# A transformer layer on 8 cores: attention probabilities of three of four groups transposed by VectorE and transfers instead of TensorE

## The chip, the cores and the metric

One Trainium2 chip, 8 of its cores. Every core runs the same program on an eighth of the batch, and the cores exchange nothing. The metric is the device time of the slowest core in microseconds. It was 199.68 us before the change (median of 3 runs, 199.65 to 200.12).

## The reference

`x` is 64 x 128 x 384 and `adj` 64 x 128 x 128, in fp32. One layer with 8 heads of 48, a feed-forward width of 1536, and a last normalization around the whole:

```python
q, k, v = split_heads(x @ wq + bq), split_heads(x @ wk + bk), split_heads(x @ wv + bv)
scores = jnp.einsum('bhqd,bhkd->bhqk', q, k) * scaling + attn_bias[:, None, :, :]
attn = jax.nn.softmax(scores, axis=-1)
ctx = jnp.einsum('bhij,bhjd->bhid', attn, v)          # then heads joined
y = _rmsnorm(x + ctx @ wo + bo, alpha1, gamma1)
ff = jax.nn.silu(y @ w1 + b1) @ w2 + b2
out = _layernorm(x + _rmsnorm(y + ff, alpha2, gamma2))
```

`attn_bias` is `adj`, one 128 x 128 matrix for each batch element, shared by its heads.

## The kernel before, in words

A core has 8 batch elements of 128 tokens. An element is a tile; two tiles make a group, so there are four groups (0 to 3) of two tiles (0 and 1). TensorE multiplies in fp32r: each large operand is split into a high and a low part, and each product is three matmuls (`product`, L470 to L481). The splits of weights, of `xT`, of the context, of x1 and of the hidden layer are work for ScalarE (high parts), VectorE and GpSimd (low parts).

The path of one tile through attention, with the lines: scores of 8 heads into two PSUM banks (`scores`, L556); VectorE adds the adjacency of the tile into `probs`, half the heads at a time (`add_adj`, L844), and takes the row maximum (`maximum`, L852); ScalarE does the exponentials and their sums, a head at a time (L695); VectorE normalizes (`normalize_probs`, L866 to L870). Then the probabilities, which have queries on partitions, must have keys there for the context product: TensorE transposes each head's 128 x 128 block by a matmul with the identity, 8 for a tile (`transpose_probs`, L574), into two PSUM banks; ScalarE copies one bank into `probsT` (L707) and VectorE the other (L861). The context product takes `v` as its weights and `probsT` as the moving operand (`context_step`, L585). The context is split (L716, L874), two small transfers bring the heads 6 and 7 to their place (`move_context`, L406), and the output projection, the residual and the first RMS norm make x1 (L882 to L894), whose transpose and split (L617, L733, L898) feed the feed-forward block (`ffn_up` L620, `silu_parts` L735, `hidden` L903, `ffn_down` L637). The feed-forward block of a group starts when both its x1 tiles are transposed and split. For group 0 it also waits for all low parts of w1 and w2, since the hidden layer lies over the stage of the weights.

`probs` and `probsT` each have one buffer for all tiles. So the addition of the next tile waits until TensorE has read `probs` (`pt_done`), and the copies into `probsT` wait until the context product of the tile before has read it (`ctx_done`).

Each engine runs a list written out by hand: `SYNC_ORDER` (all transfers, on one queue), `TENSOR_ORDER` (with the PSUM banks of each step after the @), `SCALAR_ORDER`, `VECTOR_ORDER`, `GPSIMD_ORDER`. An entry is step.group:numbers. An engine does its list in order, so a step that waits holds up all that stand behind it. `w_hi.0:n` and `w_lo.0:n` are the splits of nine late weight pieces: 0 to 2 wo, 3 to 5 w1, 6 to 8 w2. Attention of groups 1 to 3 is interleaved with work of other groups: up to the first up-projection (64.2 us) TensorE does all Q, K and nearly all V products and the attention of groups 0 and 1; attention of groups 2 and 3 lies among the feed-forward blocks of groups 0 to 2. VectorE's list of the stretch ahead of the first up-projection ends so:

```python
    norm.1:0-1 v.1:0 ctxT_lo.0:1 w_hi.0:7 v.1:1 probsT.1:0 add_adj.1:2-3 max.1:2-3 residual1.0:0 xT_split.3:0 norm.1:2
    residual1.0:1 norm.1:3 w_lo.0:5 ctxT_lo.1:0 x1_scaled.0:0-1 x1.0:0 w_lo.0:6 x1.0:1 probsT.1:1 w_lo.0:8
    x1T_lo.0:0-1 add_adj.2:0 max.2:0 add_adj.2:1 hidden.0:0 max.2:1 hidden_hi.0:0 hidden.0:1 v.2:0 hidden_hi.0:1 v.2:1
```

Of the kernel before, what the change touches and what calls it, by code (L numbers as in the profile page):

```python
# [10 lines left out]
AX_X = mybir.AxisListType.X  # L11

CORES = 8
# [27 lines left out]
    context.0:0@1 qk.2:1-3@2,5,4 probsT.0:1@6,0 scores.1:0-1@3,2,1,5 context.0:1@0 qk.2:4@6 attention_out.0:0@3
    v.1:1@2 probsT.1:0@4,6 v.2:0-1@7,0 qk.2:5@4 context.1:0@2 attention_out.0:1@6 qk.3:0-3@1,5,4,3 probsT.1:1@6,1
    v.3:0@5 qk.3:4-5@2,4 x1T.0:0-1@3,2 scores.2:0@1,6 context.1:1@4 up.0:0-3@3,2,1,6 attention_out.1:0@3 up.0:4-5@2,1
    scores.2:1@7,0 up.0:6-7@6,2 probsT.2:0@1,6 up.0:8-10@4,3,1 attention_out.1:1@2 up.0:11@7 v.3:1@4 context.2:0@0
    scores.3:0@3,6 probsT.2:1@2,1 down.0:0@0 down.0:1-5 down.0:6@7 x1T.1:0-1@3,6 down.0:7-11 up.1:0-5@1,3,6,0,7,1
# [22 lines left out]
    hidden.0:2-3 hidden_hi.0:2-3 residual1.1:0 norm.2:0-1 ctxT_lo.1:1 hidden.0:4 hidden_hi.0:4 hidden.0:5-6
    hidden_hi.0:5-6 add_adj.2:2-3 max.2:2-3 hidden.0:7 probsT.2:0 hidden.0:8-9 x1_scaled.1:0 hidden_hi.0:7-8
    residual1.1:1 norm.2:2-3 ctxT_lo.2:0 hidden.0:10 x1_scaled.1:1 hidden_hi.0:9 hidden_lo.0:8 hidden_hi.0:10  # L70
    hidden_lo.0:9 hidden.0:11 hidden_lo.0:10 hidden_hi.0:11 add_adj.3:0 max.3:0 add_adj.3:1 max.3:1 probsT.2:1
    x1.1:0-1 x1T_lo.1:0-1 y2.0:0 norm.3:0 z.0:0 y2.0:1 norm.3:1 z.0:1 hidden.1:0 out.0:0 hidden.1:1-2 hidden_hi.1:0-2
# [1059 lines left out]
```

## Time and profile before

| | |
|---|---|
| median of 3 runs | 199.68 us (199.65 to 200.12) |
| the profiled execution's own time | 199.85 us |
| its span on the slowest core (core 4) | 198.0 us |
| spans of the 8 cores | 195.3 to 198.0 us |
| mean granted TensorE clock, by core | 0.988 to 0.995 of full speed |
| busy: TensorE matmul, VectorE, ScalarE, GpSimd | 186.3, 147.9, 109.6, 75.6 us |

The span runs from the core's first instruction to its last; the 1.85 us between it and the time lie around the program. All stretches are counted from the start of the span. PE is TensorE's matmuls, PEld its weight loads, which overlap them; DVE is VectorE, ACT ScalarE, POOL GpSimd, SP the queue that issues the transfers. Durations of neighbours on one engine overlap, so a group's mean is a little more than the time from one start to the next. In the chain, a piece is the time that it adds to the end, not the time that its instructions take. L numbers are lines of the kernel.

### The profile page before, as it was taken

Reading aid. Unit: us, or ns where it says so; the run is one execution under the profiler, and the core shown is the slowest. Engines: PE = TensorE matmul, PEld = TensorE weight load, DVE = VectorE, ACT = ScalarE, POOL = GpSimd, SP = SyncE. Lnnn points to the kernel's source line nnn. Section 1 sums busy time; section 2 is a strip of 40 time slices with the busy share of each in tenths; the row PEclk is TensorE's granted clock in tenths of the full one; section 3 lists DMA queues with packets and bytes.
Section 4 is the critical chain, followed back from the end, with each engine's and each line's share of the span. In section 5 each row is a group of like instructions: output and inputs, shape, how many; then the busy total and the mean of one; then the engine's idle time right before and its main releaser. Section 6 shows DMA issues by size and latency. Waiting matters only on the chain.

```text
span 198.0 us, 3965 instructions; the slowest of 8 cores (195.3 to 198.0 us)
## 1 busy us (share of the span) xinstructions
PE 186.3 (94%) x1450; PEld 180.5 (91%) x1450; DVE 147.9 (75%) x320; ACT 109.6 (55%) x319; POOL 75.6 (38%) x84
## 2 busy tenths in 40 slices
PE   7699989999999999999999999999999999999960
PEld 6689979999999999999999999999999899999950
DVE  1283599899999779979685987489787652799454
ACT  3263588984964698945454564827377014863110
POOL 2000012305343374215257480614983520674651
PEclk9999999999999999999999999999999999999997
DMA  5966995476840202400001230000201400002202
GB/s 109 244 194 179 225 297 168 110 239 193 302 135 1 79 3 38 129 23 1 0 2 45 69 140 12 0 20 3 81 20 40 122 3 0 3 0 79 79 0 79
DMA packets 9843, 17.17 MB, mean 87 GB/s; under 512 B 1248, under 2 KB 7648, under 8 KB 9824
## 3 DMA queue, kind: packets, MB, share of 16 engines
q1 hardware_dynamic: 9824, 16.92, 29.4%
q8 instruction: 11, 0.18, 0.4%
q14 instruction: 8, 0.07, 0.1%
HBM read 13.77 MB, written 1.57 MB: 77 GB/s over the span
## 4 chain that ended last, share of the span: by engine, by line
PE 81%; DMA 7%; DVE 3%; ACT 2%; SPq 2%; POOL 2%; issue 1%; POOLq 0%; ACTq 0%
PE psum L474 67%; PE psum L594 4%; DMA stage<-watt_in 4%; PE psum L581 3%; PE psum L571 3%; DMA xT<-xT_in 3%; PE psum L523 2%; PE psum L617 1%; ACT qkT L689 1%; POOL hT_lo L1037 1%; SPq L401 1%; DVE probs L868 1%; DVE xT_lo L798 0%; DVE y L970 0%; ACT w_hi L675 0%
## 5 line engine op out<-in xcount | busy, mean ns | idle before, releaser
L1037 POOL TENSOR_TENSOR hT_lo<-hT,hT_hi 128x256 fp32r<-128x256 f32 x36 | 29.8, 837 | 43.1 <-DVE hT_hi L914 43.1
L474 PE MATMUL psum<-x1T_hi,w_hi 128*128 128x256 f32 x162 | 45.9, 284 | 0.0
L474 PE MATMUL psum<-x1T_lo,w_hi 128*128 128x256 f32 x162 | 45.3, 280 | 0.0
L474 PE MATMUL psum<-x1T_hi,w_lo 128*128 128x256 f32 x162 | 45.3, 280 | 0.0
L743 ACT ACTIVATE half_z<-psum,cols_scaled 128x256 f32<-128x256 f32 x48 | 22.5, 469 | 24.7 <-PE psum L474 11.7
L906 DVE SCALAR_TENSOR_TENSOR hT<-hT,half_z 128x256 f32<-128x256 f32 x48 | 24.5, 523 | 11.7 <-ACT hT L747 11.2
L474 PE MATMUL psum<-w_hi,hT_hi 128*128 128x384 f32 x96 | 32.8, 342 | 0.4 <-POOL hT_lo L1037 0.4
L474 PE MATMUL psum<-w_hi,hT_lo 128*128 128x384 f32 x96 | 32.3, 337 | 0.0
L474 PE MATMUL psum<-w_lo,hT_hi 128*128 128x384 f32 x96 | 32.3, 337 | 0.0
L474 PEld LDWEIGHTS psum<-x1T_hi,w_hi 128*128 128x128 f32 x162 | 30.4, 188 | 0.5 <-issue 0.3
L474 PEld LDWEIGHTS psum<-x1T_hi,w_lo 128*128 128x128 f32 x162 | 30.5, 188 | 0.0
L474 PEld LDWEIGHTS psum<-x1T_lo,w_hi 128*128 128x128 f32 x162 | 30.4, 188 | 0.0
L695 ACT ACTIVATE probs<-probs,neg_max 128x128 f32<-128x128 f32 x64 | 24.8, 389 | 5.2 <-DVE neg_max L852 5.2
L747 ACT ACTIVATE hT<-half_z 128x256 f32<-128x256 f32 x48 | 20.1, 418 | 1.5
L1047 POOL TENSOR_TENSOR rstd<-mean_square,minus_half 128x1 f32<-128x1 f32 x16 | 11.8, 752 | 22.3 <-ACT psum L758 14.6
L1003 POOL TENSOR_TENSOR w_lo<-stage,w_hi 128x384 fp32r<-128x384 f32 (+1 forms) x3 | 5.5, 1855 | 35.2 <-DVE w_hi L803 35.2
L474 PEld LDWEIGHTS psum<-w_hi,hT_hi 128*128 128x128 f32 x96 | 18.1, 188 | 0.9 <-issue 0.7
L474 PEld LDWEIGHTS psum<-w_lo,hT_hi 128*128 128x128 f32 x96 | 18.1, 189 | 0.0
L474 PEld LDWEIGHTS psum<-w_hi,hT_lo 128*128 128x128 f32 x96 | 18.1, 188 | 0.0
L808 DVE TENSOR_TENSOR w_lo<-stage,w_hi 128x1536 fp32r<-128x1536 f32 (+2 forms) x12 | 13.6, 1151 | 2.4 <-ACT w_hi L765 2.4
L675 ACT CAST w_hi<-stage 128x384 fp32r<-128x384 f32 (+2 forms) x12 | 11.5, 967 | 6.7 <-DMA stage<-w_in 3.4
L914 DVE CAST hT_hi<-hT 128x256 fp32r<-128x256 f32 x48 | 14.3, 320 | 0.7 <-PE psum L474 0.4
(104 smaller groups left out, 393.6 us busy)
## 6 DMA issues: line engine op xcount, KB each, us to landing
stage<-w_in SPq DMA_DIRECT2D x6, 768.0 KB, 9.1
stage<-watt_in SPq DMA_DIRECT2D x8, 192.0 KB, 6.3
x<-x_in SPq DMA_DIRECT2D x4, 384.0 KB, 3.5
x_gamma<-x_in SPq DMA_DIRECT2D x4, 384.0 KB, 3.6
out<-y SPq DMA_DIRECT2D x8, 192.0 KB, 1.9
xT<-xT_in SPq DMA_DIRECT2D x3, 384.0 KB, 5.1
rows<-rows_in SPq DMA_DIRECT2D x1, 960.0 KB, 7.4
stage<-watt_in SPq DMA_DIRECT2D x2, 384.0 KB, 7.6
```

Of the source, the lines that this page charges most:

```text
L474: done = nc.tensor.matmul(out, left[a](step), right[b](step), start=first and n == 0 and m == 0, stop=last and n == len(steps) - 1 and m == 2,
L571: done = nc.tensor.matmul(bank("scores", g, t, odd)[:, tokens(c)], q, k, start=True, stop=True)
L594: done = nc.tensor.matmul(bank("context", g, t)[64 * odd : 64 * (odd + 1), tokens(c)], v[:, t, h, :], probsT[:, odd * HALF + c, :], start= ...
L675: nc.scalar.copy(w_hi[:, unit, at], stage[:, unit % STAGES, at]).then_inc(hi_done[name, k].sem, 1)
L695: done = nc.scalar.activation(probs[:, j, :], probs[:, j, :], ACT.Exp, bias=neg_max[:, j : j + 1], accum_out=exp_sum[:, j : j + 1])
L743: nc.scalar.activation(half_z[:, f % RING, :], bank("up", g, f)[:, 0:NT], ACT.Identity, bias=cols_scaled[:, KD + f : KD + f + 1], scale=0. ...
L747: nc.scalar.activation(hT[:, f % RING, :], half_z[:, f % RING, :], ACT.Tanh).then_inc(tanh_done.sem, 1)
L808: nc.vector.tensor_tensor(w_lo[:, unit, at], stage[:, unit % STAGES, at], plain(w_hi[:, unit, at]), ALU.subtract).then_inc(lo_done[name, k ...
L906: nc.vector.scalar_tensor_tensor(hT[:, f % RING, :], hT[:, f % RING, :], 1.0, half_z[:, f % RING, :], ALU.add, ALU.mult).then_inc(hT_done. ...
L914: nc.vector.tensor_copy(hT_hi[:, f, :], hT[:, f % RING, :]).then_inc(hT_hi_done.sem, 1)
L1037: nc.gpsimd.tensor_tensor(hT_lo[:, f, :], hT[:, f % RING, :], plain(hT_hi[:, f, :]), ALU.subtract).then_inc(hT_lo_by_pool.sem, 1)
L1047: nc.gpsimd.tensor_tensor(rstd[:, norm, t : t + 1], mean_square[:, norm, t : t + 1], minus_half[:, :], ALU.pow).then_inc(rstd_done.sem, 1)
```

## The change

For groups 1 to 3 (`TURNED`) the transposes on TensorE and the two copies out of PSUM go. In their place:

- `xT` of these groups is laid out on the host in key order: position 4r + j of a tile holds token 32j + r. K, Q and V are computed in that order; the evacuation of Q and K reads PSUM at a step of four and writes the natural order again, V stays in key order.
- `probs` is held as quarter, head, 32 keys, so that additions, maxima, exponentials and normalization go through runs of 32.
- After the normalization VectorE transposes each 32 x 32 block in place, two instructions of 128 x 512 for a tile (`turn_probs`).
- Four transfers for a tile move the 32 partitions of one quarter of the queries each, all keys and heads, to the 128 key partitions of `probsT` (`cross_probs`): 32 partitions of 4 KB to 128 partitions of 1 KB, on SP's queue. They wait for the turns and for the context product that read `probsT` last.
- The context product of these groups waits for the transfers, and so does the addition of the next tile, which waited for TensorE's transposes. Its moving operand is read in four runs of 32.

Group 0 keeps the transposes on TensorE, with `probsT` in the new layout. All five orders are written anew.

```diff
 SYNC_ORDER = """
-    adj.0:0 wo.0:0 xT.1:0 rows.0:0 ident.0:0 heads.0:0-1 wo.0:2 xT.2:0 wo.0:1 w1.0:1 w1.0:0 w1.0:2 adj.1:0 heads.1:0-1
-    x1.0:0 ctx.0:0-1 xT.3:0 w2.0:1-2 ctx.0:2-3 rows.0:1 w2.0:0 adj.2:0 heads.2:0-1 ctx.1:0-1 x1.1:0 ctx.1:2-3
...
+    wo.0:2 adj.0:0 xT.1:0 rows.0:0 wo.0:0 ident.0:0 heads.0:0-1 wo.0:1 xT.2:0 w1.0:0 w1.0:2 xT.3:0 heads.1:0-1 w2.0:2
+    adj.1:0 x1.0:0 w1.0:1 w2.0:0 ctx.0:0-1 w2.0:1 cross.1:0 ctx.0:2-3 rows.0:1 heads.2:0-1 cross.1:1 adj.2:0 ctx.1:0-1
+    x1.1:0 ctx.1:2 heads.3:0 ctx.1:3 cross.2:0 heads.3:1 x_gamma2.0:0 adj.3:0 ctx.2:0-1 cross.2:1 cross.3:0 x1.2:0
+    ctx.2:2-3 out.0:0 x_gamma2.1:0 out.0:1 cross.3:1 ctx.3:0-1 x1.3:0 ctx.3:2-3 out.1:0-1 x_gamma2.2:0 x_gamma2.3:0
 TENSOR_ORDER = """
...
+    v.0:0-1@0,1 qk.1:0@2 scores.0:0-1@3,4,5,6 qk.1:1-5@7,0,2,3,4 probsT.0:0@7,0 qk.2:0-3@2,3,4,1 scores.1:0@5,2
+    probsT.0:1@6,7 context.0:0@0 qk.2:4@5 v.1:0-1@2,7 context.0:1@6 v.2:0-1@0,3 qk.2:5@4 attention_out.0:0@2
+    scores.1:1@7,1 qk.3:0-2@5,4,6 attention_out.0:1@7 qk.3:3@5 context.1:0@1 qk.3:4@4 scores.2:0@6,2 qk.3:5@7
+    x1T.0:0-1@5,4 v.3:0@7 context.1:1@1 up.0:0-1@5,4 attention_out.1:0@6 scores.2:1@5,2 up.0:2-8@0,4,3,1,0,4,3
+    attention_out.1:1@1 up.0:9-11@0,4,5 down.0:0@3 down.0:1-3 context.2:0@6 scores.3:0@0,2 down.0:4-5 down.0:6@4
...
+    down.1:2-5 down.1:6@0 down.1:7 x1T.2:0@2 down.1:8 x1T.2:1@7 down.1:9-11 up.2:0-6@3,1,4,6,2,5,7 attention_out.3:0@0
+    up.2:7-8@3,1 context.3:1@4 up.2:9@6 down.2:0@2 down.2:1 up.2:10-11@5,7 down.2:2-3 attention_out.3:1@3 down.2:4-5
...
 VECTOR_ORDER = """
...
+    xT_split.1:0 w_hi.0:0 v.0:0 add_adj.0:0 max.0:0 add_adj.0:1 max.0:1 xT_split.2:0 norm.0:0-1 w_lo.0:2 v.0:1
+    add_adj.0:2 max.0:2 add_adj.0:3 max.0:3 w_lo.0:3 norm.0:2-3 probsT.0:0 add_adj.1:0-1 probsT.0:1 max.1:0-1
+    ctxT_lo.0:0 w_lo.0:8 norm.1:0-1 v.1:0 turn.1:0-1 v.1:1 w_lo.0:6 xT_split.3:0 w_hi.0:7 ctxT_lo.0:1 add_adj.1:2-3
+    max.1:2-3 residual1.0:0 w_lo.0:4 norm.1:2-3 residual1.0:1 turn.1:2-3 x1_scaled.0:0-1 x1.0:0-1 w_lo.0:5 ctxT_lo.1:0
+    x1T_lo.0:0-1 add_adj.2:0 max.2:0 add_adj.2:1 v.2:0 max.2:1 hidden.0:0-1 hidden_hi.0:0-1 v.2:1 ctxT_lo.1:1 norm.2:0
...
+    QUARTERS = 4
+    TURNED = range(1, G)
...
-        probsT = sb("probsT", [P, HEADS, P])
+        probsT = sb("probsT", [P, QUARTERS, HEADS, P // QUARTERS])
...
+        def probs_of(g, heads=slice(0, HEADS)):
+
+            if g in TURNED:
+                quarters = probs[:, :, :].rearrange("p h n -> p (h n)").rearrange("p (j h r) -> p j h r", j=QUARTERS, h=HEADS)
+                return by_heads(quarters[:, :, heads, :])
+            return in_quarters(probs[:, heads, :])
...
+        def probs_read(g, t):
+
+            if g in TURNED:
+                return crossed.sem, crossed.at(g - TURNED[0], 16 * QUARTERS * (t + 1))
+            return pt_done.sem, pt_done.at(g, t + 1)
...
+            def cross_probs(g, t):
+
+                sp.wait_ge(turned.sem, turned.at(g - TURNED[0], 2 * (t + 1)))
+                if t > 0:
+                    sp.wait_ge(ctx_done.sem, ctx_done.at(g, t))
+                else:
+                    sp.wait_ge(ctx_done.sem, ctx_done.at(g - 1, TILES))
+                size = P // QUARTERS
+                for i in range(QUARTERS):
+                    sp.dma_start(probsT[:, i, :, :], probs[i * size : (i + 1) * size, :, :]).then_inc(crossed.sem, 16)
...
             def context_step(g, t):
...
+                if g in TURNED:
+                    pe.wait_ge(*probs_read(g, t))
...
-                        v[:, t, h, :], probsT[:, odd * HALF + c, :], start=True, stop=True,
+                        v[:, t, h, :], probsT[:, :, odd * HALF + c, :], start=True, stop=True,
...
-                nc.scalar.activation(qkT[:, g % 2, n, :], bank("qk", g, n)[:, 0:NT], ACT.Identity, bias=bias, scale=scale).then_inc(qk_evacuated.sem, 1)
+                tile, out = bank("qk", g, n)[:, 0:NT], qkT[:, g % 2, n, :]
+                if g in TURNED:
+                    tile = tile.rearrange("p (t r j) -> p t j r", t=TILES, j=QUARTERS)
+                    out = out.rearrange("p (t j r) -> p t j r", t=TILES, j=QUARTERS)
+                nc.scalar.activation(out, tile, ACT.Identity, bias=bias, scale=scale).then_inc(qk_evacuated.sem, 1)
...
                 if t > 0:
-                    dve.wait_ge(pt_done.sem, pt_done.at(g, t))
+                    dve.wait_ge(*probs_read(g, t - 1))
                 elif g > 0:
-                    dve.wait_ge(pt_done.sem, pt_done.at(g - 1, TILES))
+                    dve.wait_ge(*probs_read(g - 1, TILES - 1))
...
+            def turn_probs(g, n):
+
+                t, half = divmod(n, 2)
+                dve.wait_ge(probs_done.sem, probs_done.at(g, 2 * (t + 1)))
+                part = probs[:, half * HALF : (half + 1) * HALF, :].rearrange("p h n -> p (h n)")
+                nc.vector.transpose(part, part).then_inc(turned.sem, 1)
...
+    turned = np.arange(G) % (G // CORES) >= 1
+    key_order = [32 * j + r for r in range(32) for j in range(4)]
+    x_by_key = x.reshape(G, TILES, N, D).copy()
+    x_by_key[turned] = x_by_key[turned][:, :, key_order]
```

## Rows read from the trace of the kernel before

**Rows 1.** The page's head: the span, and each engine's busy time and its share.

```profile
span 198.0 us, 3965 instructions; the slowest of 8 cores (195.3 to 198.0 us)
...
PE 186.3 (94%) x1450; PEld 180.5 (91%) x1450; DVE 147.9 (75%) x320; ACT 109.6 (55%) x319; POOL 75.6 (38%) x84
```

**Rows 2.** By stretch: us; busy PE, PEld, DVE, ACT, POOL; clock; DMA share, GB/s.

```profile
28.00:64.20 36.20, 36.18 (x327) 34.45 (x327) 34.29 (x55) 27.54 (x81) 11.32 (x8) 1.00 0.56 171
64.20:191.20 127.00, 126.56 (x949) 123.87 (x947) 96.40 (x228) 68.06 (x201) 61.36 (x69) 1.00 0.13 39
...
190.00:198.00 8.00, 1.20 (x7) 0.88 (x6) 4.41 (x12) 0.58 (x2) 1.78 (x3) 0.83 0.13 49
```

**Rows 3.** The chain in order of time: start us, us, what.

```profile
44.62 0.87 PE psum L581 x8
...
63.23 1.02 PE psum L594 x16
64.25 8.12 PE psum L474 x63
...
86.17 1.02 PE psum L581 x8
...
136.98 0.87 PE psum L581 x8
```

**Rows 4.** VectorE's groups by shape: count | busy us, mean ns | idle before.

```profile
L906 DVE SCALAR_TENSOR_TENSOR hT<-hT,half_z 128x256 f32<-128x256 f32 x48 | 24.5, 523 | 11.7 <-ACT hT L747 11.2
L914 DVE CAST hT_hi<-hT 128x256 fp32r<-128x256 f32 x48 | 14.3, 320 | 0.7 <-PE psum L474 0.4
...
L861 DVE COPY probsT<-psum 128x512 f32<-128x512 f32 x8 | 5.5, 684 | 0.4 <-PE psum L581 0.3
```

**Rows 5.** VectorE's timeline ahead of the feed-forward block: start us, us, instruction [idle before].

```profile
45.94 0.96 DVE L803 CAST w_hi<-stage 128x1536 fp32r<-128x1536 f32 x1 [0.49 <-DMA stage<-w_in]
46.81 0.55 DVE L827 TENSOR_TENSOR v<-psum,rows 128x384 f32<-128x384 f32 x1
...
49.08 1.27 DVE L852 TENSOR_REDUCE neg_max<-probs 128x4 f32<-128x512 f32 x2
...
50.73 0.55 DVE L796 CAST xT_hi<-xT 128x768 fp32r<-128x768 f32 x1
51.31 0.96 DVE L798 TENSOR_TENSOR xT_lo<-xT,xT_hi 128x768 fp32r<-128x768 f32 x1
...
54.28 1.75 DVE L808 TENSOR_TENSOR w_lo<-stage,w_hi 128x1536 fp32r<-128x1536 f32 x1
55.94 0.69 DVE L874 TENSOR_TENSOR ctxT<-psum,ctxT 128x512 fp32r<-128x512 f32 x1
...
62.47 1.01 DVE L898 TENSOR_TENSOR x1T_lo<-psum,x1T_hi 128x384 fp32r<-128x384 f32 x2
```

**Rows 6.** ScalarE's groups by shape, the same columns.

```profile
L675 ACT CAST w_hi<-stage 128x1536 fp32r<-128x1536 f32 x5 | 7.4, 1477 | 3.4 <-DMA stage<-w_in 3.4
L689 ACT ACTIVATE qkT<-psum,cols 128x256 f32<-128x256 f32 x12 | 5.6, 470 | 0.8 <-PE psum L474 0.6
...
L707 ACT COPY probsT<-psum 128x512 f32<-128x512 f32 x8 | 4.6, 580 | 1.2 <-PE psum L581 1.2
```

**Rows 7.** SP's timeline: start us, us that the issues hold the queue.

```profile
53.36 1.27 SPq L401 DMA_DIRECT2D qkT_last<-qkT  x2
```

**Rows 8.** Transfers by kind: count, KB each, median us from issue to landing.

```profile
stage<-w_in SPq DMA_DIRECT2D x6, 768.0 KB, 9.1
...
qkT_last<-qkT SPq DMA_DIRECT2D x8, 96.0 KB, 2.8
ctxT<-ctxT SPq DMA_DIRECT2D x16, 48.0 KB, 2.2
```

More of the change, by code:

```diff
@@ L11 @@
 AX_X = mybir.AxisListType.X
+AX_XY = mybir.AxisListType.XY
 CORES = 8
@@ L41 @@
[L41 to L45, printed above, removed]
@@ new lines @@
+    scores.3:1@4,2 v.3:1@3 up.1:4-10@5,6,0,5,6,0,7 down.1:0@5 up.1:11@3 down.1:1 attention_out.2:1@6 context.3:0@4
+    down.1:2-5 down.1:6@0 down.1:7 x1T.2:0@2 down.1:8 x1T.2:1@7 down.1:9-11 up.2:0-6@3,1,4,6,2,5,7 attention_out.3:0@0
+    up.2:7-8@3,1 context.3:1@4 up.2:9@6 down.2:0@2 down.2:1 up.2:10-11@5,7 down.2:2-3 attention_out.3:1@3 down.2:4-5
+    down.2:6@4 down.2:7 x1T.3:0-1@1,6 down.2:8-9 up.3:0@5 down.2:10 up.3:1@7 down.2:11 up.3:2-8@0,3,1,6,2,5,7
+    down.3:0@0 up.3:9-11@3,1,6 down.3:1-5 down.3:6@2 down.3:7-11
@@ L68 @@
[L68 to L72, printed above, removed]
@@ new lines @@
+    y2.0:1 add_adj.3:0-1 max.3:0-1 hidden.1:0-2 z.0:1 norm.3:0-1 hidden_hi.1:0-1 turn.3:0-1 ctxT_lo.2:1 hidden.1:3
+    hidden_hi.1:2 hidden.1:4 hidden_hi.1:3-4 hidden.1:5 v.3:0 hidden_hi.1:5 hidden.1:6 v.3:1 hidden.1:7
+    hidden_hi.1:6-7 add_adj.3:2-3 max.3:2 hidden.1:8-9 hidden_hi.1:8-9 hidden_lo.1:8-9 hidden.1:10 residual1.2:0
+    hidden_hi.1:10 residual1.2:1 hidden.1:11 hidden_hi.1:11 ctxT_lo.3:0 max.3:3 hidden_lo.1:10 out.0:0-1 x1_scaled.2:0
+    norm.3:2 x1.2:0 x1_scaled.2:1 x1.2:1 norm.3:3 y2.1:0 x1T_lo.2:0-1 turn.3:2-3 y2.1:1 z.1:0 hidden.2:0-1
@@ new lines @@
+    hidden_hi.2:0-1 hidden.2:2 z.1:1 hidden.2:3 hidden_hi.2:2 hidden.2:4 hidden_hi.2:3-4 hidden.2:5-6 hidden_hi.2:5-6
+    ctxT_lo.3:1 hidden.2:7-8 hidden_hi.2:7-8 hidden.2:9 hidden_lo.2:8 hidden_hi.2:9 hidden_lo.2:9 hidden.2:10
+    hidden_hi.2:10 hidden.2:11 out.1:0 hidden_hi.2:11 hidden_lo.2:10 residual1.3:0-1 x1_scaled.3:0 out.1:1
+    x1_scaled.3:1 x1.3:0-1 x1T_lo.3:0-1 y2.2:0 z.2:0 hidden.3:0-1 hidden_hi.3:0 y2.2:1 hidden_hi.3:1 hidden.3:2-3
+    hidden_hi.3:2-3 hidden.3:4 hidden_hi.3:4 hidden.3:5-6 hidden_hi.3:5-6 hidden.3:7-8 hidden_hi.3:7 hidden.3:9
@@ L84 @@
+    hidden_hi.3:8-9 hidden_lo.3:8-9 hidden.3:10 out.2:0 hidden_hi.3:10 hidden.3:11 hidden_hi.3:11 hidden_lo.3:10 z.2:1
+    out.2:1 last.3:1 y2.3:0 z.3:0 y2.3:1 z.3:1 out.3:0-1
 """
 GPSIMD_ORDER = """
-    w_lo.0:0-1 add_bo.0:0 w_lo.0:7 rstd1.0:0-1 x1_b2.0:0-1 hidden_lo.0:0-1 add_bo.1:0 hidden_lo.0:2-6 rstd1.1:0
-    hidden_lo.0:7 rstd1.1:1 hidden_lo.0:11 add_gamma2.0:0 rstd2.0:0 x1_b2.1:0 rstd3.0:0 rstd2.0:1 rstd3.0:1
-    hidden_lo.1:0-1 x1_b2.1:1 hidden_lo.1:2-6 add_bo.2:0 hidden_lo.1:7 hidden_lo.1:11 add_gamma2.1:0 rstd1.2:0-1
@@ L840, in add_adj @@
                 if t > 0:
-                    dve.wait_ge(pt_done.sem, pt_done.at(g, t))
+                    dve.wait_ge(*probs_read(g, t - 1))
                 elif g > 0:
-                    dve.wait_ge(pt_done.sem, pt_done.at(g - 1, TILES))
+                    dve.wait_ge(*probs_read(g - 1, TILES - 1))
+                size = P // QUARTERS
                 nc.vector.tensor_tensor(
-                    probs[:, heads, :], heads_of(bank("scores", g, t, half)),
-                    adj[:, t : t + 1, :].to_broadcast([P, HALF, P]), ALU.add,
+                    probs_of(g, heads), in_quarters(heads_of(bank("scores", g, t, half))),
+                    adj[:, t, :].rearrange("p (j r) -> p j r", j=QUARTERS).unsqueeze(1).to_broadcast([P, HALF, QUARTERS, size]), ALU.add,
                 ).then_inc(scores_biased.sem, 1)
```

82 lines of the change are left out of this document (37 added, 45 removed).

## The prediction

> **What bounds the kernel now.** I read four views, from coarse to fine. The page's head comes first: TensorE is busy 186.3 of 198.0 us, VectorE 147.9, ScalarE 109.6 [rows 1]. A mean says nothing about stages, so the busy time by stretch comes next. From 28 us to the start of the feed-forward block at 64.2 us TensorE is busy for 36.18 of 36.20 us, and from there to its last matmul for 126.56 of 127.0; the granted clock is 1.00 (2.4 GHz) in both [rows 2]. In the last stretch, 190 to 198 us, it works for 1.20 of 8 us [rows 2]; by difference the rest of its idle time lies in the first 28 us. So work taken off TensorE counts in full, as long as another engine does not end the stretch instead. The same rows say where that is near: VectorE is busy for 34.29 of 36.20 us in the first stretch (95%), but for 96.40 of 127.0 (76%) in the second. The chain in order of time, third, prices what is removed, and VectorE's own timeline, fourth, shows how close it runs to TensorE just before the feed-forward block.
>
> **TensorE: what goes.** Six of eight tiles lose their eight transposes. In the chain five of these six blocks last 0.87 us and one, the second of group 2, 1.02 [rows 3], 5.37 us together: 1.74 in the first stretch (group 1), 3.63 in the second (groups 2 and 3). The context matmuls stay, 1.02 us for a block of 16 [rows 3]. They now read each head's probabilities as four runs of 32; no row shows such a read. I take the same time, the nearest row being the same matmuls with one run; a tenth more (an estimate) would be 0.6 us in all.
>
> **VectorE: what comes.** Each of the six tiles loses one copy of 128x512 out of PSUM (0.684 us) and gains two transposes in place of 128x512 [rows 4]. No row shows that operation. Bounds: a cast without a second operand takes 0.320 us for 256 elements, twice that for 512 as a run of two, so 0.64 at the most by that row and perhaps 0.45 in one piece; the dearest row for each element, 0.523 us for 256, gives 1.05 [rows 4]. The nearest in width and type is the 128x512 copy: 0.68 alone, and in a pair, where ends overlap, 1.27 for both, 0.64 each, as two reductions of that shape show [rows 4, 5]. I take 0.64. A tile then costs VectorE 1.28 - 0.68 = 0.6 us more (0.2 to 1.4). In the second stretch that is 2.4 us beside 30 us of idle time: nothing. In the first it is 1.2 us on an engine with 1.9 us idle.
>
> Adding, reducing, exponentials and normalizing on the reordered probabilities move the same elements in runs of 32 instead of 128; I take no change, with at most 0.1 us an instruction (an estimate), hidden in the second stretch.
>
> **ScalarE.** Six copies of 0.580 us go [rows 6]. Eighteen evacuations of Q and K now read PSUM at a step of four elements. At 0.470 us unchanged this is a gain of 3.5 us on an engine that is not the bound. The bound above: if each element cost four times as much, by the slope between the 128x512 and the 128x1536 rows (0.580 and 1.477 us, 0.88 ns an element), 3 x 256 x 0.88 = 0.68 us more each [rows 6]. I take zero, the nearest row being the same read without the step; the end stays for the range and a rival.
>
> **The transfers and their queue.** Four issues for each tile join SP's queue. The heads, which also move SBUF to SBUF, hold it for 1.27 us per pair, 0.63 each [rows 7], so a crossing takes 2.5 us to issue, 15 us over six tiles. The last one lands 2.2 to 2.8 us later by the moves of context and heads, 9.1 if it stands behind a weight load [rows 8]. From the end of the transposes to the landing: 4.7 to 5.3 us, at worst 11.6, and never under 2.2. I take 5.
>
> The Trainium skill speaks against this form of transfer: in "SBUF — State Buffer", section Door 1, a transfer that touches 32 partitions reaches half of the ports, 189 GB/s against 328 in its table. Our source is always 32 partitions. By that page a tile's 512 KB would take an estimated 2.8 us, more than the issuing, and the one crossing that is on the path would end 0.3 us later, for 196.5 instead of the 196.2 below; no row of before has such a source of full size.
>
> **What the new waits hold up.** The probabilities have one buffer, so the next tile's addition of the adjacency now waits until the crossing has landed, where it waited for the transposes on TensorE. In group 1 the second tile's addition stands behind five steps of VectorE after the transposes: an evacuation of v (0.55 us), a low part of weights (1.75), the split of xT (0.55 and 0.96), a cast of weights (0.96) and a low part of the context (0.69), 5.5 us by the same steps in the timeline [rows 5], so a crossing of 5 us is just covered. Behind it stand the rest of that softmax, the two transposes, both residual steps of group 0 and its x1. Those end in x1's low part, which ran at 62.47 to 63.48 us, less than a microsecond ahead of the feed-forward block [rows 3, 5]. This is the stretch's real limit: VectorE has the same list as before plus 1.2 us, has a small cast and one evacuation (0.55 us) of it ahead of 28 us now, and the crossing leaves no slack. On SP, group 1's crossing has the context moves, late rows and heads of group 2 behind it; those feed the output projection and the scores that now close the stretch. So I cost the first stretch at zero: TensorE's 1.74 us turn into waiting, and the feed-forward block starts at 64.2 us again.
>
> In the second stretch the crossings have cover. Group 2's first context now comes after the whole up-projection and four steps of the down-projection, and group 3's second after nine up-projection steps; a step is nine matmuls, 0.13 us each (8.12 us for 63) [rows 3], so over 10 us in either case against 5. The nearest thing to a late one is the pair of context moves of group 3's first tile, which stands behind the second tile's crossing on SP; it needs 1.28 + 2.5 + 1.27 + 2.2 = 7.3 us from the low part of group 2's x1, against seven up-projection steps ahead of its user, 7.6 us (the same row, with its nine wider matmuls counted one and a half times). I cost it at zero, with up to 1 us in the range.
>
> The start is replanned (weights in another order), with the same wait for xT of group 2 at its end; zero, up to 0.5 us either way. The end after the last matmul is the same work: zero.
>
> **The sum.** 3.63 us from the second stretch, zero from the rest. The profiled execution lasted 199.85 us for a span of 198.0; the median of the runs shown is 199.68, 0.17 lower. 199.85 - 3.63 = 196.2 us, and I keep that figure, as 0.17 is inside what a measurement tells apart (0.3%, or 0.6 us).
>
> **Rivals.**
> - The whole 5.37 us arrives: 194.5. It needs VectorE to reach x1 1.7 us earlier with more to do; the 1.9 us of idle time there are for it, the 95% against it. 12%.
> - Second-stretch stalls: additions of groups 2 and 3 waiting for crossings delay the hidden-layer products on VectorE, which follow in the same queue and feed the down-projection, or the context moves wait behind crossings on SP. About half the gain is lost, 2 us: 198.2. For it: SP's order is fixed and a crossing blocks it; against it: 24% idle VectorE. 16%.
> - Slower: group 1's first crossing stands behind two 768 KB weight loads and lands after 2.5 + 9.1 = 11.6 us. VectorE then sits in the addition of group 1's second tile for 6.1 us beyond its cover and x1 of group 0 is as late; with the second stretch's 3.63 off, 199.85 + 6.1 - 3.63 = 202.3. It decides against the change from a crossing of 9.1 us on (5.5 of cover and 3.63). For it, the loads are ordered just ahead; against it, a low part of weights (1.75 us), two normalizations, an evacuation (0.55) and the transposes (1.28) lie between their issue and the crossing's. 12%.
> - ScalarE is slowed by the stepped read: twelve evacuations in the first stretch would add 8 us to its 27.5 of 36.2, less 1.2 for the copies, and leave it under 2 us idle; half of it on the path is 4 us, 200.2, and its waits could also hide nearly all. The Trainium skill, "PSUM — Partial Sum Buffer", Specifications, says that a pattern that is not contiguous slows matmuls a lot; here it is ScalarE that reads so, and no row of before shows it. 10%.
>
> **The numbers.** The forecast has 50%, by itself from 195.2 to 197.4 (the strided reads, the start and a late context move). Outside the range I leave the slower rival and the ends of two others: 194.0 to 199.8. Faster by over 0.3%: the forecast, full gain, most of the second rival and half the fourth, 0.81. Within 0.3%: 0.07. Slower: 0.12.
>
> **What would show it.** Right: no TensorE transposes of probabilities after group 0; feed-forward starting at 63 to 65 us with some 2 us of TensorE idle ahead of it; nearly none from there to the last matmul, some 3.6 us earlier; transposes at 0.6 to 0.7 us; crossings landing in about 5. Wrong: an earlier block (full gain), Q and K evacuations well over 0.47 us, VectorE waiting for DMA at the addition by more than 2 us, or TensorE idle in the second stretch by more than 1 us.

## The result and the profile after

The changed kernel takes 198.77 us (median of 14 runs), the kernel before 199.80 beside it (14 runs). The ratio, in which two of the 14 runs that fell in a slower state (the longest 214.85 us) are left out, is 0.9936, with an interval of 0.9909 to 0.9962: faster by 0.6%, 1.3 us, where the prediction said 1.8%, 3.63 us.

The slowest core of the profiled execution (199.35 us) has a span of 197.6 us, against 198.0 in [rows 1]. The spread over the cores has grown: 192.8 to 197.6 us, against 195.3 to 198.0. The shortest span fell by 2.5 us, the longest by 0.4, and the metric goes by the longest. So two cores have to be read beside each other. L numbers are lines of the kernel that a row is from. First the page's head and the spans of two cores:

```profile
span 197.6 us, 3873 instructions; the slowest of 8 cores (192.8 to 197.6 us)
...
PE 184.5 (93%) x1402; PEld 177.1 (90%) x1402; DVE 155.0 (78%) x326; ACT 107.0 (54%) x313; POOL 73.1 (37%) x84
```

```profile
core 1: 197.6 us, clock 0.980
...
core 4: 192.8 us, clock 0.990
```

Now the stretches, which answer to [rows 2], on core 1, the slowest. The columns are those of [rows 2]. The feed-forward block begins at 67.97 us here.

```profile
28.00:67.97 39.97, 36.79 (x303) 33.62 (x300) 34.75 (x55) 26.11 (x78) 9.47 (x7) 0.96 0.61 173
67.97:190.79 122.82, 122.81 (x915) 120.15 (x915) 102.11 (x233) 66.78 (x197) 59.73 (x68) 1.00 0.22 58
36.00:40.00 4.00, 1.03 (x11) 0.79 (x8) 1.36 (x3) 2.08 (x3) 0.00 (x0) 0.92 1.01 289
39.00:43.00 4.00, 3.61 (x15) 3.61 (x16) 4.00 (x7) 3.20 (x12) 1.83 (x1) 0.57 0.91 283
```

The same on core 4, the fastest, where the block begins at 63.2:

```profile
28.00:63.20 35.20, 34.10 (x293) 30.94 (x291) 34.18 (x53) 24.85 (x76) 8.86 (x7) 1.00 0.65 186
63.20:186.00 122.80, 122.80 (x915) 120.15 (x915) 102.08 (x233) 66.84 (x197) 59.46 (x68) 1.00 0.22 58
...
39.00:43.00 4.00, 4.00 (x34) 3.58 (x33) 3.93 (x7) 2.70 (x11) 0.20 (x1) 1.00 0.82 245
```

Two things are to be seen. From the first up-projection to the last matmul both cores need 122.8 us, where the kernel before needed 127.0 [rows 2]: 4.2 us less, and TensorE is idle for at most 0.01 us of it (0 to 0.32 us over the eight cores). What differs between the two lies ahead of the block. Between 36 and 40 us core 1's TensorE works for 1.03 of 4 us, and from 39 to 43 its granted clock is 0.57, while core 4 runs 34 matmuls at full clock. The chain in order of time on core 1 shows what TensorE waited for:

```profile
29.42 2.01 SPq L473
...
31.47 7.10 DMA adj<-adj_in
...
38.64 0.70 DVE probs L889
...
39.39 6.00 PE psum L511 x27
...
66.94 1.02 PE psum L634 x16
67.97 3.91 PE psum L511 x27
```

L473 loads a piece of w2 (768 KB) and holds the queue for 2.01 us. Right behind it goes the adjacency of group 1 (128 KB), which lands 7.10 us after its issue. VectorE's addition for group 1 waits for it, TensorE waits for VectorE. In the kernel before, the adjacency stood ahead of group 1's heads, and the w2 piece came after the addition; the adjacency landed at 31.5 to 34.2 us, some 4 us ahead of its use on every core. VectorE's timeline on core 1 has the wait, and the new operation of the change:

```profile
38.64 1.29 DVE L889 TENSOR_TENSOR probs<-psum,adj 128x512 f32<-128x512 f32 x2 [3.46 <-DMA adj<-adj_in]
...
47.00 1.29 DVE L923 STREAM_TRANSPOSE probs<-probs 128x512 f32<-128x512 f32 x2
```

TensorE's timeline, same place: it is idle for 2.97 us and then starts a 128x256 matmul every 0.21 us; before the wait it was one every 0.12.

```profile
32.23 0.28 PE L511 MATMUL psum<-xT_hi,w_hi 128*128 128x256 f32 x1
32.35 0.28 PE L511 MATMUL psum<-xT_lo,w_hi 128*128 128x256 f32 x1
...
39.39 0.58 PE L511 MATMUL psum<-xT_hi,w_hi 128*128 128x256 f32 x1 [2.97 <-DVE probs L889]
39.77 0.41 PE L511 MATMUL psum<-xT_lo,w_hi 128*128 128x256 f32 x1
39.98 0.41 PE L511 MATMUL psum<-xT_hi,w_lo 128*128 128x256 f32 x1
```

The same wait of VectorE was 0 to 3.5 us by core, the wait of ScalarE for the w2 piece itself (L715, ahead of group 1's exponentials in its list) 1.2 to 4.1 us. ScalarE's timeline on core 1:

```profile
37.92 1.47 ACT L715 CAST w_hi<-stage 128x1536 fp32r<-128x1536 f32 x1 [4.13 <-DMA stage<-w_in]
```

The priced operations came out as follows: VectorE's groups (answering to [rows 4]), ScalarE's (to [rows 6]), SP's timeline (to [rows 7]) and the crossings among the transfers (to [rows 8]).

```profile
L923 DVE STREAM_TRANSPOSE probs<-probs 128x512 f32<-128x512 f32 x12 | 7.9, 690 | 0.1
```

```profile
L733 ACT ACTIVATE qkT<-psum,cols 128x256 f32<-128x256 f32 x12 | 5.6, 469 | 2.9 <-PE psum L511 2.9
```

```profile
48.33 2.55 SPq L451 DMA_DIRECT2D probsT<-probs  x4
```

```profile
probsT<-probs SPq DMA_DIRECT2D x24, 128.0 KB, 2.6
```

### The profile page after: what moved, and what is told of

Read it like the earlier page. It is cut to its first block, busy times and chain, and to the rows that moved or that the text cites. A ratio compares the mean times of both kernels' runs of the same rounds, so it can differ in the third digit from the quotient of the medians.

```text
span 197.6 us, 3873 instructions; the slowest of 8 cores (192.8 to 197.6 us)
## 1 busy us (share of the span) xinstructions
PE 184.5 (93%) x1402; PEld 177.1 (90%) x1402; DVE 155.0 (78%) x326; ACT 107.0 (54%) x313; POOL 73.1 (37%) x84
## 4 chain that ended last, share of the span: by engine, by line
PE 82%; DMA 9%; SPq 3%; ACT 2%; issue 1%; DVE 1%; POOL 1%; POOLq 0%; ACTq 0%; DVEq 0%
PE psum L511 72%; PE psum L634 4%; DMA adj<-adj_in 4%; PE psum L608 3%; DMA xT<-xT_in 3%; DMA qkT_last<-qkT 2%; PE psum L560 2%; ACT qkT L733 1%; PE psum L657 1%; SPq L473 1%; SPq L427 1%; POOLq L135 0%; DVE probs L889 0%; POOL rstd L1100 0%; POOL rstd L1107 0%
## 5 line engine op out<-in xcount | busy, mean ns | idle before, releaser
L1090 POOL TENSOR_TENSOR hT_lo<-hT,hT_hi 128x256 fp32r<-128x256 f32 x36 | 28.8, 808 | 24.5 <-DVE hT_hi L967 24.5
L1100 POOL TENSOR_TENSOR rstd<-mean_square,minus_half 128x1 f32<-128x1 f32 x16 | 10.0, 624 | 29.2 <-ACT psum L802 15.4
L889 DVE TENSOR_TENSOR probs<-psum,adj 128x512 f32<-128x512 f32 x16 | 10.6, 682 | 7.2 <-DMA adj<-adj_in 3.5
L715 ACT CAST w_hi<-stage 128x384 fp32r<-128x384 f32 (+2 forms) x12 | 11.4, 966 | 8.0 <-DMA stage<-w_in 4.4
## 6 DMA issues: line engine op xcount, KB each, us to landing
stage<-watt_in SPq DMA_DIRECT2D x8, 192.0 KB, 6.2
out<-y SPq DMA_DIRECT2D x8, 192.0 KB, 1.9
```

The costliest lines, as they stand in the source:

```text
L715: nc.scalar.copy(w_hi[:, unit, at], stage[:, unit % STAGES, at]).then_inc(hi_done[name, k].sem, 1)
L889: nc.vector.tensor_tensor(probs_of(g, heads), in_quarters(heads_of(bank("scores", g, t, half))), adj[:, t, :].rearrange("p (j r) -> p j r" ...
L1090: nc.gpsimd.tensor_tensor(hT_lo[:, f, :], hT[:, f % RING, :], plain(hT_hi[:, f, :]), ALU.subtract).then_inc(hT_lo_by_pool.sem, 1)
L1100: nc.gpsimd.tensor_tensor(rstd[:, norm, t : t + 1], mean_square[:, norm, t : t + 1], minus_half[:, :], ALU.pow).then_inc(rstd_done.sem, 1)
```

## The experiments

No kernel leaves work out. Some add work without use, as said there. "Block" is the start of the first up-projection matmul, earliest and latest core, in the profiled execution; spans likewise. Each ratio is to the kernel before as it ran beside that kernel: 199.72 to 199.96 us, and 201.15 us beside e9 and e10.

| kernel | block, us | spans, us | ratio to before |
|---|---|---|---|
| before | 61.5 to 64.2 | 195.3 to 198.0 | 1 |
| after | 63.0 to 67.9 | 192.8 to 197.6 | 0.9936 [0.9909, 0.9962] |
| e1: adjacency early | 62.4 to 67.1 | 192.0 to 197.1 | 0.9906 [0.9871, 0.9940] |
| e2: adjacency just ahead of the w2 piece | 62.7 to 67.4 | 192.5 to 198.1 | 0.9981 [0.9944, 1.0017] |
| e3: before, adjacency early | 62.0 to 64.4 | 195.8 to 198.4 | 1.0004 [0.9978, 1.003] |
| e4: e1 and transposes put back as a load | 62.5 to 66.1 | 195.7 to 199.6 | 1.0045 [1.0016, 1.0075] |
| e5: e1 and two pieces swapped | 62.6 to 65.2 | 192.2 to 194.9 | 0.9871 [0.9846, 0.9897] |
| e6: the swap alone | 62.8 to 67.6 | 192.4 to 197.1 | 0.9968 [0.9937, 0.9999] |
| e7: e5, group 1's crossings later | 69.3 to 71.9 | 199.9 to 203.4 | 1.0241 [1.0216, 1.0266] |
| e8: e5, group 1 on TensorE | 64.2 to 67.5 | 194.1 to 197.5 | 0.9989 [0.9974, 1.0005] |
| e9: e5, more cover | 62.9 to 65.1 | 192.9 to 195.3 | 0.9840 [0.9806, 0.9873] |
| e10: e9, context behind up | 62.4 to 65.5 | 194.0 to 196.9 | 0.9901 [0.9867, 0.9935] |

**The late adjacency alone (e1, e2, e3).** Theory L: the adjacency that lands late takes the gain. Three kernels: the changed one with the adjacency of group 1 loaded ahead of the w1 pieces, into idle space, so that it waits for nothing (e1); the changed one with only the order of two transfers exchanged (e2); the kernel before with the early load (e3).

```diff
-    wo.0:2 adj.0:0 xT.1:0 rows.0:0 wo.0:0 ident.0:0 heads.0:0-1 wo.0:1 xT.2:0 w1.0:0 w1.0:2 xT.3:0 heads.1:0-1 w2.0:2
-    adj.1:0 x1.0:0 w1.0:1 w2.0:0
+    wo.0:2 adj.0:0 xT.1:0 rows.0:0 wo.0:0 ident.0:0 heads.0:0-1 wo.0:1 xT.2:0 adj.1:0 w1.0:0 w1.0:2 xT.3:0 heads.1:0-1 w2.0:2
+    x1.0:0 w1.0:1 w2.0:0
...
+        def adj_of(g):
+            return x_gamma2[:, :, 0:P] if g == 1 else adj[:, :, :]
```

> The changed kernel, with the adjacency of group 1 loaded ahead of the first w1 load into the space of x_gamma2 (unused until later), so that it no longer stands behind a w2 load of 768 KB. Theory L (the late adjacency ate the gain): the wait of VectorE for it (0.6 to 3.5 us by core) and TensorE's idle time and half clock behind it go, the slowest core comes near the fastest one of the changed kernel, span 192.5 to 194, time 194.5 to 196, 0.974 to 0.981 of the kernel before. Rival V (VectorE bounds the first stretch on every core and the wait only shows idle time that it has anyway): no change, 198 to 199. Rival C (the crossings spread the cores): no change either, and the spread of spans stays at 4 us.

> The changed kernel with one edit in the order of the transfers: the adjacency of group 1 is issued just before the w2 load that it stood behind. Theory L: most of what the early load gives, 195 to 197, as the load still stands behind xT and the heads and delays the w2 load by up to 1.5 us. Rivals V and C: 198 to 199.

> The kernel before with the same early load of group 1's adjacency. Theory L: its adjacency was not late, TensorE had no idle time there, so 199.2 to 200.2, the same as before. If an early adjacency were a gain of its own, whatever the change: 197 or less.

Theory L falls as the whole cause: e1 was to take 194.5 to 196 us and took 198.15, e2 195 to 197 and took 199.6. In e1 no core waits for that adjacency any more, and the addition starts at 34.1 to 36.0 us (after: 34.6 to 38.6), but the time hardly moves. ScalarE's timelines of e1, on core 7 (span 197.1) and then on core 3 (192.0), say why: the next late load, the w2 piece, takes the place.

```profile
38.73 1.48 ACT L721 CAST w_hi<-stage 128x1536 fp32r<-128x1536 f32 x1 [5.22 <-DMA stage<-w_in]
```

```profile
35.00 1.48 ACT L721 CAST w_hi<-stage 128x1536 fp32r<-128x1536 f32 x1 [2.56 <-DMA stage<-w_in]
```

Its cast stands ahead of group 1's exponentials in ScalarE's list, so the core on which the load lands last is last. The order alone (e2) brings nothing: the adjacency is in time, but the w2 piece is late, and ScalarE waits up to 5.25 us for it. The kernel before gains nothing from an early adjacency (e3), so e1's move is worth something only where that load is late.

**Both late loads (e5, e6).** The pieces w2[2] and w1[2] change places in the lists of ScalarE and VectorE; w1[2] has been loaded earlier.

```diff
-    qk.0:0-5 qk.1:0 w_hi.0:2 exp.0:0-2 qk.1:1 exp.0:3 qk.1:2-5 w_hi.0:1 w_hi.0:3 qk.2:0 exp.0:4-7 probsT.0:0 w_hi.0:8
+    qk.0:0-5 qk.1:0 w_hi.0:2 exp.0:0-2 qk.1:1 exp.0:3 qk.1:2-5 w_hi.0:1 w_hi.0:3 qk.2:0 exp.0:4-7 probsT.0:0 w_hi.0:5
...
-    squares1.0:0-1 ctxT_hi.1:0 w_hi.0:5 qk.3:3-5
+    squares1.0:0-1 ctxT_hi.1:0 w_hi.0:8 qk.3:3-5
```

(and the same exchange of w_lo.0:8 and w_lo.0:5 on VectorE.)

> The kernel with the early adjacency, and the high and low part of the third w2 piece change places with those of the third w1 piece, which was loaded some 10 us earlier: ScalarE no longer waits for a fresh w2 load (2.2 to 5.2 us by core) ahead of group 1's exponentials. Theory L2 (two steps of group 1's softmax stand behind fresh weight loads, one through the adjacency, one through ScalarE's queue): with both off, the spread of spans falls to 2 us or less, the feed-forward block starts at 61.5 to 63.5 us on all cores, time 194 to 195.5. Rival V (VectorE and the crossings set the first stretch anyway): 197.5 to 198.5, as with the early adjacency alone.

> The changed kernel with the change of places of the two weight pieces alone; the adjacency stays behind the w2 load. Theory L2: one of the two late loads is left, so nothing or little is gained, 197.5 to 199, with VectorE waiting for the adjacency. If ScalarE's wait were the only cause: 194 to 195.5.

Either alone gives little that can be told from the changed kernel (0.9906 and 0.9968 beside 0.9936, all intervals overlap); the two together give 0.9871, clear of it. The slowest span falls from 197.6 to 194.9 us, while the fastest hardly moves (192.8 and 192.2). So the two loads took 1.3 us, somewhat over half of the 2.3 us by which the changed kernel missed the forecast, each hiding the other (in e6 VectorE waits up to 3.6 us for the adjacency, in e1 ScalarE up to 5.2 for the w2 piece). The rest is not theirs: e5 was to take 194 to 195.5 us with the block at 61.5 to 63.5, and took some 197 with the block at 62.6 to 65.2.

**TensorE's share (e4).** Eight transposes of the identity ahead of each context product of groups 2 and 3, into the banks that the context then overwrites; their results are not used.

```diff
                 free_bank("context", g, t)
+                if g > 1:
+                    for h in range(HEADS):
+                        nc.tensor.transpose(bank("context", g, t)[:, tokens(h % HALF)], ident[:, :], ident[:, :])
```

> The first kernel of this call with eight transposes of the identity put back on TensorE ahead of each context product of groups 2 and 3, into the context's own bank, their result overwritten; nothing else waits for them. If TensorE is the bound of the whole second stretch, all of their 4 x 0.87 = 3.5 us appear: 3.3 to 3.8 us more than the first kernel. If VectorE or the crossings had become the bound there, under 2 us.

From the first up-projection to the last matmul, on core 0, first e1 and then e4 (columns as in [rows 2]):

```profile
62.93:185.82 122.89, 122.89 (x917) 120.23 (x915) 102.56 (x233) 66.74 (x197) 59.97 (x68) 1.00 0.22 58
```

```profile
63.13:189.60 126.47, 126.47 (x949) 123.91 (x947) 101.90 (x233) 66.93 (x197) 59.42 (x68) 1.00 0.21 56
```

3.58 us for 32 transposes, at 100% busy in both: in this stretch TensorE is the bound and the removed transposes count in full. In the total it was 1.4% of 199.96, 2.8 us, a little under the expectation; the first stretch, with its late loads, differs from run to run.

**The crossings of group 1 (e7).** e5 with four small transfers (64 values from each of 32 partitions, into a spare buffer) on SP ahead of each of group 1's two crossings.

```diff
+                if g == 1:
+                    if t > 0:
+                        sp.wait_ge(extra.sem, 16 * QUARTERS)
+                    for i in range(QUARTERS):
+                        sp.dma_start(spare[:, i, :], probs[i * size : (i + 1) * size, 0, 0:64]).then_inc(extra.sem, 16)
                 for i in range(QUARTERS):
                     sp.dma_start(probsT[:, i, :, :], probs[i * size : (i + 1) * size, :, :]).then_inc(crossed.sem, 16)
```

> The kernel with the early adjacency and the change of places, with four small transfers (64 bytes for each of 128 partitions) issued ahead of each of group 1's two crossings, which start some 2.5 us later for it. If the crossings of group 1 are covered by other work, as the prediction had it for the first: under 1 us more. If the first stretch is a chain through both: 4 to 5 us more. Through one: 2 to 2.5 us.

The ratio rose by 0.037, 7.4 us for two delays of 2.55 us each, more than the 4 to 5 us expected of a chain through both. SP's timeline, TensorE's timeline and the stretches of core 2 (of span 203.4):

```profile
61.65 2.54 SPq L462 DMA_DIRECT2D spare<-probs  x4
64.23 2.55 SPq L464 DMA_DIRECT2D probsT<-probs  x4
```

```profile
54.55 0.41 PE L524 MATMUL psum<-w_hi,ctxT 128*128 128x384 f32 x1 [2.74 <-DVE probs L902]
69.83 1.98 PE L647 MATMUL psum<-probsT,v 128*64 128x128 f32 x16 [3.79 <-DMA probsT<-probs]
```

```profile
52.00:64.00 12.00, 9.46 (x73) 8.77 (x74) 10.22 (x18) 7.97 (x28) 1.79 (x3) 0.86 0.38 119
64.00:76.00 12.00, 8.21 (x47) 7.42 (x46) 6.57 (x10) 1.76 (x6) 3.81 (x3) 0.72 0.40 98
```

From the end of the turn to the landing, the first crossing took 8.4 us instead of e5's 5.2 and the second 8.35 instead of 4.8, as means of the eight cores: some 6.7 us more, and the block starts 7.1 us later. So both crossings lie on the path to the feed-forward block with hardly any slack. From its start to the last matmul it then takes 1.2 us longer: a longer wait of TensorE costs more than itself, as after the second one the granted clock is 0.50 from 70 to 76 us, and the context block of 16 takes 1.98 us instead of 1.02 [rows 3].

**Is group 1 worth turning? (e8).** e5 with `TURNED = range(2, G)`: group 1's eight transposes a tile go back to TensorE, its two copies to ScalarE and VectorE, and its two crossings go.

```diff
-    TURNED = range(1, G)
+    TURNED = range(2, G)
...
-    ctxT_lo.0:0 w_lo.0:5 norm.1:0-1 v.1:0 turn.1:0-1 v.1:1
+    ctxT_lo.0:0 w_lo.0:5 norm.1:0-1 v.1:0 probsT.1:0 v.1:1
```

> The kernel with the early adjacency and the change of places, with the transposes of group 1 back on TensorE (two blocks of eight, two copies each on ScalarE and VectorE, no crossings for group 1); groups 2 and 3 as changed. If the first stretch is set by VectorE and the crossings: the same or up to 2 us less than the kernel of this call with both edits, though TensorE has 1.74 us more. If TensorE sets it: 1 to 2 us more.

It is 1.2% slower than e5, 2.4 us, which is what was expected if TensorE sets the stretch, and a little more. But neither engine is full ahead of the block: VectorE is busy for 83 to 85% of the time from 41 us on (94 to 99% in e5), and TensorE is idle for 1.2 to 2.7 us from 28 us on. No core's VectorE waits for a transfer between 26 and 68 us; it waits for TensorE instead, on core 3 (span 197.5) so (VectorE's timeline):

```profile
60.80 0.69 DVE L912 COPY probsT<-psum 128x512 f32<-128x512 f32 x1 [2.23 <-PE psum L624]
```

The order was planned for the turned form, so e8 gives what the return costs in that order, not what a replanned one would. The kernel before, planned for group 1 on TensorE, starts the block at 64.2 us on its latest core, 1.0 us ahead of e5. So it is not shown that turning group 1 pays; a kernel with the list of before up to the block, and groups 2 and 3 alone turned, was not run.

**What is left in e5 (e9, e10).** In e5 VectorE still waits 1.3 us for the first crossing on the slowest core. Ahead of that it loses 1.5 us there to GpSimd, on a low part of weights that takes 3.26 us instead of 1.75 (last section). e9 moves this low part behind group 1's first turn; in its trace the two engines no longer meet there on any core, so it takes away both. e10 adds to this that TensorE does two up-projection steps ahead of group 1's second context product.

```diff
-    ctxT_lo.0:0 w_lo.0:5 norm.1:0-1 v.1:0 turn.1:0-1 v.1:1 w_lo.0:6
+    ctxT_lo.0:0 norm.1:0-1 v.1:0 turn.1:0-1 v.1:1 w_lo.0:5-6
...
-    x1T.0:0-1@5,4 v.3:0@7 context.1:1@1 up.0:0-1@5,4
+    x1T.0:0-1@5,4 v.3:0@7 up.0:0-1@5,4 context.1:1@1
```

> e5 with one low part of weights (w_lo.0:5, 1.75 us) moved on VectorE from ahead of group 1's normalization to behind its first transposes: the first crossing starts up to 1.9 us earlier and gets 1.75 us more of cover, the work stays the same. Theory C (what is left of the spread is the wait for the first crossing, 1.3 us on e5's slowest core and 0.4 to 0.5 on three others): that wait goes and the slowest core comes 1 us earlier, ratio 0.980 to 0.984. Theory V (VectorE's list as a whole sets the stretch, and the wait is only where its slack shows; VectorE now waits for the exponentials instead): no change against e5 beyond 0.3%, ratio 0.985 to 0.990.

> e9 with the context product of group 1's second tile moved on TensorE behind the first two up-projection steps, so that the second crossing no longer stands ahead of the feed-forward block. Theory C2 (the second crossing holds the block): in e5 TensorE waits 0.2 to 0.4 us for it on four cores and the context block itself takes 1.02 us; the block starts 0.3 to 1.3 us earlier than in e9, ratio 0.3 to 0.6% lower. Theory V (the low part of x1 on VectorE, which ends less than a microsecond after the context block in e5, holds it): 0.3 us at most, no difference to be measured.

e9 has the lowest ratio here (0.9840, the end of theory C's range), but its interval overlaps e5's and reaches into theory V's, and the kernel before ran longer beside it than beside e5: as a time it is inconclusive. Its trace says more. No core waits for group 1's first crossing any more, and still the block starts at 62.9 to 65.1 us, as in e5. From 41 to 64 us VectorE is busy for 21.92 to 22.80 of 23 us by core (95 to 99%), on core 0 and core 2 so:

```profile
41.00:64.00 23.00, 22.52 (x34) 1.00 0.56 159
...
41.00:64.00 23.00, 22.80 (x34) 1.00 0.53 145
```

So with the loads and the crossing out of the way VectorE is nearly full. It is not alone in that. The chain in order of time on core 2 leaves VectorE at 49 us, with the low part of group 0's second context; its move lands at 51.9 us, and from there TensorE works up to the block without a wait:

```profile
48.36 0.61 DVE ctxT L933
...
49.66 2.22 DMA ctxT<-ctxT
...
51.93 2.90 PE psum L517 x18
```

e10 measures the distance between the two. With group 1's second context product (1.02 us) out of the way TensorE waits at the block for x1's low part from VectorE on every core (0.1 to 0.7 us), and the block starts 0.52 us after that low part; in e9 it starts 0.9 to 1.4 us after it. So in e9 both engines reach the block within a microsecond of each other, and neither alone is shown to set the stretch. The time does not fall by the 0.3 to 0.6% of theory C2; the ratio is higher by 0.6%. The moved product now lies in the block, which lasts 124.2 to 124.8 us instead of 122.9 to 123.5, and VectorE loses time, as its evacuation of group 2's v needs that product. VectorE's timeline of e10, core 0:

```profile
67.40 0.56 DVE L877 TENSOR_TENSOR v<-psum,rows 128x384 f32<-128x384 f32 x1 [1.54 <-PE psum L640]
```

## Why the prediction was right and wrong

The sign was right, the size was not: 3.63 us were forecast, 1.3 came. The forecast is 0.982 of the before; the change gave 0.9936, and the change without its two late loads 0.9871. That the time came out near the 198.2 of the second rival is luck: what that rival describes did not happen.

- **TensorE, second stretch: right.** 3.63 us forecast; 127.0 became 122.8. Busy time fell by 3.75, and the 0.44 us of idle time that was there (a wait for GpSimd's low part of the hidden layer) went too, which the forecast did not have. e4 puts 3.58 back.
- **Context product with four runs: right.** 1.02 us a block as before.
- **The turn: right.** 0.69 us alone and 1.29 for a pair, for 0.64 each forecast; the nearest row, a copy of the same shape, was the right one to take.
- **The stepped read of Q and K: right.** 469 ns, 470 before. So the rival on ScalarE falls. The rule cited with it, the Trainium skill's "PSUM — Partial Sum Buffer", Specifications, is on matmuls; this read by ScalarE shows nothing of it.
- **The crossing: nearly right.** Issue 2.55 us as forecast, 2.6 us to landing as a median, and 4.5 to 5.8 us from the end of the turn to the last landing, for 5. In the changed kernel VectorE waited 0.2 to 0.7 us for the first crossing on four cores, on the others 0.1 us or not at all. On e5's slowest core the fourth transfer took 4.26 us, as its chain below shows, and from the end of the turn (45.17 us) to the addition it was 6.3 us, beyond the forecast's 5.3. The page "SBUF — State Buffer" of the Trainium skill, Door 1, would have it bound by the ports at an estimated 2.8 us. The four issues alone take 2.55 us here, so the runs can't show whether that limit exists.

```profile
38.67 3.18 DVE w_lo L858
...
43.86 1.31 DVE probs L929 x2
...
45.19 0.62 SPq L457
...
47.14 4.26 DMA probsT<-probs
...
51.49 0.06 DVE probs L895
```

- **"Just covered": right, and sharper than put.** e7 shows no slack on either of group 1's two crossings.
- **Second-stretch stalls: did not come.** TensorE is idle there for 0 to 0.32 us by core.
- **The whole 5.37 us: did not come.** The block starts at 63.0 us at the earliest, 61.5 in the kernel before.
- **The slower rival did not come**: no crossing stood behind the weight loads for 11.6 us. It looked at late weight loads, but at the wrong victim.
- **The step that failed** is the one sentence "The start is replanned (weights in another order) ... zero, up to 0.5 us either way", and with it the zero for the first stretch. The reordered SP list was taken as neutral; it put a 768 KB piece ahead of a 128 KB one that is needed first, and ScalarE's list put the cast of that piece ahead of group 1's exponentials. The waits for the two are 0 to 3.5 us on VectorE and 1.2 to 4.1 us on ScalarE, by core. The block began at 67.9 us on the slowest core instead of 64.2: 3.7 of 4.2 us gone. The prediction's own sign of being wrong, VectorE waiting for DMA at the addition by more than 2 us, came on four cores (2.4 to 3.5 us), but for the adjacency. The diff showed both orders, and the rows of the weight loads (9.1 us to landing, [rows 8]) were at hand; the prediction used them for the crossing alone.
- **"VectorE sets the first stretch": in part, and its zero was too low.** As forecast, TensorE's 1.74 us there turned into waiting: from 28 us to the block it is idle for 1.2 to 1.9 us in e9, for 0 to 0.2 in the kernel before. But without late loads the block still starts at 65.2 us (e5) or 65.1 (e9) on its latest core instead of 64.2, so a term put at nothing cost about 1.0 us. That is near the 1.2 us that VectorE gained in work, and VectorE is 95 to 99% busy; that this work is the cause is argued, not shown, as TensorE reaches the block within a microsecond of it. That TensorE's 1.74 us are worth nothing there is not shown either: e8, which puts them back, is 2.4 us slower than e5, but in an order not made for it.

Part of the changed kernel's loss is the halved clock and not the wait. On core 1 a 128x256 matmul comes every 0.21 us instead of 0.12 from 39.4 to about 42.6 us, some 1.4 us of TensorE's work. How much of it reached the block can be read from cores 2 and 3, on which group 1's addition starts at 37.60 and 37.54 us and TensorE goes on at 38.35 and 38.29. Core 2 keeps the full clock, core 3 runs at half from 39 to 42 us. VectorE does the same on both up to 44.5 us, then on core 3 it waits for the slower TensorE, as VectorE's timelines of core 2 and then core 3 show:

```profile
44.48 0.55 DVE L871 TENSOR_TENSOR v<-psum,rows 128x384 f32<-128x384 f32 x1
...
45.43 0.56 DVE L871 TENSOR_TENSOR v<-psum,rows 128x384 f32<-128x384 f32 x1 [0.92 <-PE psum L634]
```

The block starts at 65.7 us on core 2 and at 66.8 on core 3. So some 1.1 us of the two slowest cores' loss is the clock, by this one pair. What stays open is why one core's load takes longer than another's.

## What to carry over

When a change rewrites an issue order, price the order as an edit of its own: for each moved transfer, say what now stands ahead of it in the queue, how long that holds the queue, and which step waits for it, on every engine that has it in its list. On several cores the slowest one sets the time, and what spreads the cores apart (here a landing time that differs by core) must have slack, or a gain that every core has in full is lost on one. When two late loads feed the same step, moving one shows little; move both before judging either.
